# Routing of the mixture of depths inside the first cross attention, and a new order of side work in both

**Profile.** One profiled execution on the slowest core, in us unless ns is written; L12 is line 12 of the kernel. 1 busy time (PEld: TensorE's weight loads), 2 busy tenths in 40 slices (PEclk: granted clock), 3 DMA queues, 4 the chain that ended last, 5 costly groups with the idle time before them and its releaser, 6 DMA issues. The chain is left out here.

```text
span 2726.8 us, 44343 instructions
## 1 busy us (share of the span) xinstructions
PE 2324.1 (85%) x13938; PEld 1449.0 (53%) x13939; DVE 1431.7 (53%) x3865; ACT 1129.5 (41%) x2652; POOL 739.8 (27%) x852
## 2 busy tenths in 40 slices
PE   4999999789954488669999999967778689999998
PEld 2455555445542245323444333334446579999997
DVE  3766666234359235247777777444445643333333
ACT  1665666323311244127777777622222023333332
POOL 3111111132323222133222322033322233333333
PEclk8999999889976689879999999988887699999999
DMA  4232222100010430022222222010003612222221
GB/s 147 83 94 84 81 78 79 34 5 5 3 53 0 70 61 10 18 70 67 66 69 71 71 71 70 15 41 6 9 5 138 249 28 35 35 35 34 38 33 25
DMA packets 134893, 148.73 MB, mean 55 GB/s; under 512 B 25374, under 2 KB 119240, under 8 KB 134600
## 3 DMA queue, kind: packets, MB, share of 16 engines
q1 hardware_dynamic: 121048, 128.83, 15.8%
q0 software_dynamic: 13680, 17.84, 4.1%
HBM read 100.71 MB, written 46.01 MB: 54 GB/s over the span
## 5 line engine op out<-in xcount | busy, mean ns | idle before, releaser
L447 ACT ACTIVATE self_probs<-self_score_ps 128x512 f32<-128x512 f32 (+3 forms) x1024 | 481.1, 516 | 330.9 <-PE self_score_ps L768 169.3
L586 DVE TENSOR_REDUCE self_neg_max<-self_max_ps 128x1 f32<-128x512 f32 x512 | 329.0, 685 | 155.5 <-PE self_max_ps L754 149.6
L754 PE MATMUL self_max_ps<-self_k_stack,self_q_stack 96*128 96x512 bf16 (+3 forms) x1024 | 354.5, 351 | 37.5 <-DVE self_neg_max L583 17.7
L765 PE MATMUL self_score_ps<-self_q_stack,self_k_stack 99*128 99x512 bf16 (+3 forms) x1024 | 344.5, 344 | 1.6 <-ACT self_probs L447 1.6
L2211 ACT ACTIVATE x_stream<-experts_up_ps,experts_bias_now 128x128 f32<-128x128 f32 x568 | 162.0, 368 | 382.2 <-PE experts_up_ps L2432 382.2
L583 DVE CUSTOM_DVE_ANT_0 self_masked<-self_max_ps,self_later 128x128 f32<-128x128 f32 (+3 forms) x512 | 235.0, 488 | 119.3 <-PE self_max_ps L754 108.0
L2432 PEld LDWEIGHTS experts_up_ps<-experts_tileT,x_stream 128*128 128x128 f32 x2272 | 266.9, 193 | 5.2 <-issue 1.6
L2432 PE MATMUL experts_up_ps<-experts_tileT,x_stream 128*128 128x128 f32 x2272 | 267.3, 276 | 1.2 <-DVE x_stream L2348 1.2
L2442 PE MATMUL experts_down_ps<-experts_down,x_stream 128*128 x1136 | 256.8, 379 | 0.0
L779 PE MATMUL self_out_ps<-self_probs,self_values 128*32 128x512 f32 (+3 forms) x2048 | 231.8, 524 | 3.3 <-ACT self_probs L447 1.4
L2442 PEld LDWEIGHTS experts_down_ps<-experts_down,x_stream 128*128 128x128 f32 x1136 | 210.4, 190 | 25.7
(11 more groups left out here) (281 smaller groups left out, 3778.5 us busy)
## 6 DMA issues: line engine op xcount, KB each, us to landing
self_parts_dram<-self_parts SPq DMA_DIRECT2D x64, 384.0 KB, 2.4
self_q_stack<-self_parts_dram SPq DMA_DIRECT2D x384, 64.0 KB, 2.2
self_k_stack<-self_parts_dram SPq DMA_DIRECT2D x384, 64.0 KB, 2.3
experts_up<-moe_up_dram SPq DMA_DIRECT2D x8, 1024.0 KB, 8.3
experts_down<-moe_down_dram SPq DMA_DIRECT2D x8, 1024.0 KB, 10.6
x_stream<-x_dram SPq DMA_DIRECT2D x8, 512.0 KB, 8.3
expert_rows_dram<-experts_down SPq DMA_DIRECT2D x8, 512.0 KB, 6.2
out_dram<-x_stream SPq DMA_DIRECT2D x8, 512.0 KB, 8.5
```

Of the source, the lines that this page charges most:

```text
L447: act.activation(probs[:, i % 8, 0:w], score_ps[:, (16 * n + i) % 3, 0:w], ACT.Exp).then_inc(exp_done, 1)
L586: dve.tensor_reduce(neg_max[:, n % 2, t, h:h + 1], max_ps[:, i % 2, 0:w], AX, ALU.max, negate=True).then_inc(max_read, 1)
L754: last = pe.matmul(max_ps[:, i % 2, 0:w], q_stack[0:ROWS, h, P * t:P * t + P], k_stack[0:ROWS, h, 0:w], start=True, stop=True)
L765: last = pe.matmul(score_ps[:, m % 3, 0:w], k_stack[0:KROWS, head, P * j:P * j + P], q_stack[0:KROWS, head, S - w:S], start=True, stop=not ...
```

**Starting point.**

| | before |
|---|---|
| time, median of 3 (lowest to highest) | 2728.5 us (2728.2 to 2729.51) |
| profiled execution: its time, span of its trace | 2728.54 us, 2726.8 us |
| PE (TensorE) busy | 2324.1 us, 85% |
| DVE (VectorE) busy | 1431.7 us, 53% |
| ACT (ScalarE) busy | 1129.5 us, 41% |
| POOL (GpSimd) busy | 739.8 us, 27% |
| first copy by ScalarE for the router's choice, `depths_back` | 803.57 us |
| last `depths_squares` | 890.36 us |

**Computes.**

```python
# cross attention: q from layernorm(x), k and v from the context
logits = einsum('bhqd,bhkd->bhqk', qh, kh) * scale        # the second one adds the mask
out = einsum('bhqk,bhkd->bhqd', softmax(logits), vh)
x = x + (out.transpose(0, 2, 1, 3).reshape(8, 512, 256) @ wo + bo)

# mixture of depths
h = layernorm(x)
scores = h @ w_router
_, idx = top_k(scores, 128)                               # in order of score
x_sel = take_along_axis(h, idx[:, :, None], axis=1)
a = causal_attention(rmsnorm(x_sel, g1)) @ W_out.T        # 128 rows a batch
f = silu(h2 @ W1.T) * (h2 @ W2.T) @ W3.T                  # h2 = rmsnorm(x_sel + a, g2)
x = x + h.at[arange(8)[:, None], idx].set(x_sel + a + f)
```

**Modification.** The router leaves `mixture_of_depths` and becomes optional work of `cross_attention`, two batches behind the attention; what it leaves (`back`, `chosen`, `mean_sq`) sits in a `Routed` object that lives through both. The order of side work becomes one list, `order`, and half of a batch's output is now turned and normalised before the other half is multiplied. `k_blocks` has three buffers; `o_raw` one. The weights of the mixture of depths are loaded in the block that uses them.

```diff
-        k_blocks = sb("k_blocks", [P, 2, 2, 8, S2])
+        k_blocks = sb("k_blocks", [P, 3, 2, 8, S2])
-        o_raw = sb("o_raw", [P, 2, 4, S])
+        o_raw = sb("o_raw", [P, 4, S])
...
-        def quarter(b, s):
...
+        def order(b):
+            more, next2, last = b + 1 < B, b + 2 < B, b - 1 >= 0
+            choice = routed and b >= 2
+            steps = [("S", b, 0)]
+            steps += [("ob", b - 1, 0)] * last + [("M", b + 1, 0)] * more + [("xt", b + 2, 0)] * next2
+            steps += [("PV", b - 1, 1)] * last + [("xt", b + 2, 1)] * next2
+            steps += [("S", b, 1)]
+            steps += [("ot", b - 1, 2)] * last + [("M", b + 1, 1)] * more + [("sr", b - 2, 0)] * choice
+            steps += [("ot", b - 1, 3)] * last + [("q", b + 2, 0)] * next2
+            steps += [("S", b, 2)]
+            steps += [("q", b + 2, 1)] * next2 + [("M", b + 1, 2)] * more + [("ob", b - 1, 1)] * last + [("PV", b, 0)]
+            steps += [("e", b - 1, 0)] * last
+            steps += [("S", b, 3)]
+            steps += [("ot", b, 0)] + [("M", b + 1, 3)] * more + [("bk", b - 2, 0)] * choice + [("e", b - 1, 1)] * last
+            steps += [("ch", b - 2, 0)] * choice + [("ot", b, 1)] + [("v", b + 1, 0)] * more
+            return steps
...
+        closing = [("ob", B - 1, 0), ("PV", B - 1, 1)] + [("sr", B - 2, 0)] * routed + [("ot", B - 1, 2), ("ot", B - 1, 3), ("ob", B - 1, 1)]
+        closing += [("bk", B - 2, 0), ("ch", B - 2, 0)] * routed + [("e", B - 1, 0), ("e", B - 1, 1)]
+        closing += [("sr", B - 1, 0), ("bk", B - 1, 0), ("ch", B - 1, 0)] * routed
...
 # gpsimd
                 for b in range(B):
+                    if routed and b >= 2:
+                        add_normed(b - 2)
                     if b + 1 < B:
                         shift(b + 1, 0)
+                    if b + 2 < B:
+                        add_bias(b + 2)
+                    if b + 3 < B:
+                        spread_keys(b + 3)
+                    if b + 1 < B:
                         shift(b + 1, 1)
+                    if b + 3 < B:
+                        inverse_deviation(b + 3)
...
 # vector
+                def route_statistics(b):
+                    dve.wait_ge(x_done, 2 * b + 2)
+                    wait(dve, r_ln_aggr, TT * b)
+                    for t in range(TT):
+                        dve.bn_stats(r_stats[:, t], c.x[:, b, t]).then_inc(r_ln_stats, 1)
...
+                def route_scores(b):
+                    dve.wait_ge(r_ln_rstd, b + 1)
...
+                        dve.tensor_scalar(h[:, t], c.x[:, b, t], r_mean_var[:, t, 0:1], r_rstd[:, t:t + 1], ALU.subtract, ALU.mult).then_inc(h_done, 1)
...
+                        dve.scalar_tensor_tensor(product[:, t], h[:, t], 1.0, router_row[:], ALU.mult, ALU.mult,
+                                                 accum_out=score[:, t:t + 1]).then_inc(scored, 1)
+                def compare(b, tiles):     # counts of higher and of tied scores, as before, for some tiles
...
+                def choose(b):             # rank, then the one-hot pick, as before
...
                 for b in range(B):
+                    more, next3, choice = b + 1 < B, b + 3 < B, routed and b >= 2
+                    if choice:
+                        route_statistics(b - 2)
                     if more:
                         maxima(b + 1, 0)
+                    if choice:
+                        route_scores(b - 2)
                     if more:
                         maxima(b + 1, 1)
                     if b >= 1:
+                        normalise(b - 1, 2)
+                        normalise(b - 1, 3)
+                    if choice:
+                        compare(b - 2, (0, 1))
                     if more:
                         maxima(b + 1, 2)
+                    if choice:
+                        compare(b - 2, (2, 3))
+                        choose(b - 2)
                     if b >= 1:
+                        add(b - 1, 0)
+                    normalise(b, 0)
                     if more:
                         maxima(b + 1, 3)
+                    if next3:
+                        statistics(b + 3)
+                    if b >= 1:
+                        add(b - 1, 1)
+                    normalise(b, 1)
+                    if more:
                         valued(b + 1)
+                    if next3:
+                        layer_norm(b + 3)
...
 # mixture_of_depths: the routing block goes; its loads move to the block that uses them
+                sp.dma_start(wqkv[:], w_qkv.rearrange("(k p) n -> p k n", p=P)).then_inc(loaded, 16)
+                for i, gain in enumerate((gain1, gain2)):
+                    sp.dma_start(gains[:, i], gain).then_inc(loaded, 16)
...
+                pool.wait_ge(loaded, 16 * 3)
+                pool.tensor_scalar(wqkv[:, :, 0:D], wqkv[:, :, 0:D], HD ** -0.5, None, ALU.mult).then_inc(scaled, 1)
```

More of the change, by code:

```diff
@@ L812, in self_attention, with cross_attention @@
     nc.all_engine_barrier()
-def cross_attention(nc, c, name, w_q, w_k, w_v, w_o, bias_q, bias_k, bias_v, bias_o, ctx_t, ctx_twice, mask=None):
-    masked = mask is not None
+def cross_attention(nc, c, name, w_q, w_k, w_v, w_o, bias_q, bias_k, bias_v, bias_o, ctx_t, ctx_twice, mask=None, router=None):
+    masked, routed = mask is not None, router is not None
     made = []
@@ L859, in cross_attention @@
             with_mask = sb("with_mask", [P, 2, 2, 4, S2])
+        if routed:
+            router_row = sb("router_row", [P, D])
+            column, before = sb("column", [P, P]), sb("before", [P, P])
+            r_stats, r_mean_var = sb("r_stats", [P, TT, 6]), sb("r_mean_var", [P, TT, 2])
+            r_var_eps, r_rstd = sb("r_var_eps", [P, TT]), sb("r_rstd", [P, TT])
+            h = sb("h", [P, TT, D])
+            product = sb("product", [P, TT, D])
+            score = sb("score", [P, TT])
+            score_rows = sb("score_rows", [P, S])
+            above, tied = sb("above", [P, TT, S], BF16), sb("tied", [P, TT, P], BF16)
+            counts, rank = sb("counts", [P, TT, 3]), sb("rank", [P, TT])
+            pick = sb("pick", [P, TT, P])
+            squares = sb("squares", [P, D])
+            back, chosen, mean_sq = router.back, router.chosen, router.mean_sq
+            COUNTS = 3 * TT - 1
         general = ps("general", [P, 2, S])
@@ L907, in cross_attention @@
[L907 to L911, removed]
+        if routed:
+            router_loaded, router_ready = sem("router_loaded"), sem("router_ready")
+            r_ln_stats, r_ln_aggr, r_ln_eps, r_ln_rstd, h_done, h_added = (
+                sem(s) for s in ("r_ln_stats", "r_ln_aggr", "r_ln_eps", "r_ln_rstd", "h_done", "h_added"))
+            scored, sr_full, sr_copied, counted, ranked, picked = (
+                sem(s) for s in ("scored", "sr_full", "sr_copied", "counted", "ranked", "picked"))
+            bk_full, bk_copied, ch_full, ch_copied, sq_done = (
+                sem(s) for s in ("bk_full", "bk_copied", "ch_full", "ch_copied", "sq_done"))
@@ L912, in cross_attention @@
+        steps = opening + [step for b in range(B) for step in order(b)] + closing
+        uses = [step for step in steps if step[0] not in ("S", "M", "PV")]
         place = {use: m for m, use in enumerate(uses)}
@@ L934, in _ @@
                 sp.dma_start(out_bias[:], bias_o).then_inc(rest_loaded, 16)
+                if routed:
+                    sp.dma_start(router_row[:], router.weights).then_inc(router_loaded, 16)
                 for b in range(B):
@@ L1042, in _, with scores_copied, chosen_kept @@
                 queries(1, 1)
+                def scores_copied(b):
+                    act.wait_ge(sr_full, b + 1)
+                    wait(act, counted, COUNTS * b)
+                    act.activation(score_rows[:], general[:, bank("sr", b, 0)], ACT.Copy).then_inc(sr_copied, 1)
+                def chosen_kept(b):
+                    act.wait_ge(bk_full, b + 1)
+                    act.activation(back[:, b], general[:, bank("bk", b, 0)], ACT.Copy).then_inc(bk_copied, 1)
+                    act.wait_ge(ch_full, b + 1)
+                    act.activation(chosen[:, b], general[:, bank("ch", b, 0), 0:D], ACT.Copy).then_inc(ch_copied, 1)
+                    act.wait_ge(ch_copied, b + 1)
+                    wait(act, sq_done, b)
+                    act.activation(squares[:], chosen[:, b], ACT.Square, accum_out=mean_sq[:, 0, b:b + 1]).then_inc(sq_done, 1)
                 for b in range(B):
@@ L1046, in _ @@
                     if b >= 1:
+                        turned_back(b - 1, 0)
+                    if next2:
+                        transposed(b + 2, 0)
+                    if b >= 1:
                         copy_out(b - 1, 1)
                     if next2:
-                        transposed(b + 2, 0)
                         transposed(b + 2, 1)
                     exponentials(b, 1)
+                    if routed and b >= 2:
+                        scores_copied(b - 2)
```

(118 more changed lines are left out.)

297 lines of the change are left out of this document (70 added, 227 removed).

**Estimate beforehand.** TensorE was taken to bound the first cross attention, VectorE the router behind it. Savings of 70 us there and 33 us in the second cross attention sum to 103 us: 2,625 us predicted, between 2,595 and 2,662.

**Outcome.** Faster: a run takes 1.8% less time than it did.

| | before | after |
|---|---|---|
| time, median (lowest to highest), 4 runs each | 2728.35 us (2725.16 to 2729.51) | 2678.99 us (2674.09 to 2680.87) |
| ratio after to before, 95% interval | | 0.9819 (0.9806 to 0.9832) |
| profiled execution: time, span | 2728.54, 2726.8 us | 2679.13, 2677.0 us |
| first exponential of batch 0 to that of batch 7, first cross attention | 203.4 us | 224.5 us |
| from there to the first copy for the chosen rows | 143.7 us | 82.2 us |

The change is 49 us faster, about half of the 103 us that were forecast. The last three rows are read from ScalarE's timeline: 40.4 us come out of the first two blocks and 11.9 out of the second cross attention; 2.5 us are lost again in scattered places.

A forecast was written before the change was run, and what follows sets the result against it.

The forecast's parts named there:

- The routed batch was to stay near 30.5 us: First cross attention: with router work under it, a batch stays near 30.5 us, 6 us more in all.
- The danger that the forecast did name: VectorE, strictly in order, stretches routed batches to 45 us; second cross attention gains nothing; about 2,745 us; slower: 0.03.
- 28 us of routing: End of first cross attention: routing of the last two batches stays exposed, partly in series, an estimated 28 us.
- 15 us to pass until the next part starts: Start of the part after the router: 15 us exposed, as its weights now come after a barrier.
- 33 us were to come from the second cross attention: Second cross attention: period falls from 37.45 to 32.5 us, seven times 5, less little: 33 us saved.
- The key-block wait of 4.04 us: Second cross attention: TensorE idles 4.04 us a period for key blocks, which get a third buffer.
- the wait for a normalised output: Second cross attention: TensorE idles 2.24 us a period for a normalised output; the new order takes such waits away.

**Why the prediction was right in direction and wrong in size.**

The direction was right: **the kernel is 49 us faster because the routing of six batches is done under the first cross attention (31 us: with the new order alone, the router left behind the attention, the kernel took 2713.15 us) and because the new order shortens the second cross attention (the other 18 us).** The forecast gain of 103 us was about twice too large. In the traces the missing 54 us fall into four parts: 15.1 in the batches of the first cross attention, 14.9 between its last batch and the next part, 21.1 in the second cross attention, 2.5 scattered.

- *The routed batch was to stay near 30.5 us, 6 us more in all.* Batch 7 began 21.1 us late relative to batch 0, not 6. The forecast took the 2.9 us of TensorE's waits in a batch of 29.9 us as room that the new order would free. With the order alone the batch still took 29.9 us: old waits went, but new ones of 1.36 and 1.13 us came. With the router in it TensorE was busy for 30.0 us (29.5 in the forecast) and waited 0.83 and 1.05 us for VectorE, which makes 31.9 us; two of the four full routed batches took 33.6, where part of TensorE's work ran at the lower clock. These four batches account for 11.2 of the 21.1 us, batches 0 and 1, which carry no router work, for 5.2, and batch 6 for 4.7.
- A mechanism that the forecast didn't name made it worse: GpSimd's addition of h to the stream ran against one of VectorE's products in every batch (0.42 us became 2.57). It did so in the kernel before too, where its price was inside the router's 10.9 us of VectorE a batch; new is that TensorE's attention work now stands behind it. With the addition moved behind the products, and nothing else, the kernel took 2664.45 us, 15 to 17 us less than the change, and the full routed batches 31.35 us, all at full clock. The danger that the forecast did name, VectorE's strict order stretching the batches to 45 us, came in a smaller form: full routed batches took 31.9 to 33.6 us.
- *28 us of routing were to stay exposed at the end, and 15 us to pass until the next part starts.* With the 24.3 us that batch 7 took before, from its first exponential to its last output copy, that makes 67.3 us; measured were 82.2. Without the routing of the last two batches this stretch took 48.7 us, and the kernel was 37 us faster. So that routing costs 33.5 us here, not 28: TensorE takes its steps in order, so that batch 7's own transposes and output stood behind batch 6's scores and one-hot rows (waits of 6.31 and 4.63 us). The remaining 48.7 us were 39.3 in the forecast. Batch 7 still does the routing of batch 5, and with that alone it took 29.25 us to its last output copy (22.65 with the order alone); and the output projection and the addition behind that copy, about 7 us, had no term at all. The start of the next part was right in kind, slightly large: 12.3 us, with weights loaded after the barrier at 259 GB/s.
- *33 us were to come from the second cross attention, from 37.45 to 32.5 us a period.* This term fell short most. Measured 11.9 us in the change (14.4 with the order alone), at 34.16 us a period. The key-block wait of 4.04 us went as forecast. But the wait for a normalised output, which the forecast listed beside it, stayed at 2.68 us; and the addition of the output, now behind a maximum and a batch's statistics on VectorE, made a new wait of 2.45 us, after which TensorE's work ran slower (2.07 us for value rows that took 1.13). And the period was counted for all batches: the opening, not looked at, grew. TensorE stood still 12.76 us there, behind GpSimd's bias additions moved ahead of a layer norm's inverse deviation; batch 0 took 37.2 us for 30.8 and batch 1 41.8 for 36.7, so that 11.5 us of what the later batches gained were lost.
- Why the opening resisted a simple mend is shown too: with the inverse deviation put ahead, the layer norm's subtractions met the additions and took 6.90 us for 1.38; with the additions held back as well they took 1.39. How much of the kernel's time that brings was not settled (2670.69 us, interval of the ratio 0.9733 to 0.9815).

**What to carry to other kernels.**

When work moves under a busy engine, add its time on that engine in full; count waits there as room only where the trace of the new order alone shows them gone. Look in the trace before for instructions of the moved work that hold each other up: what delays only that work there can delay the busy engine in its new place, and here moving one wait cured it. For the last items of a pipeline, follow the chain engine by engine in program order, since work put ahead of the last item's own steps delays those too. A gain per period holds for the steady batches; the first ones need a look of their own.

**What was not expected of the hardware.**

A product of two operands on VectorE (128x256, 0.42 us) took 2.57 us while GpSimd ran an addition of 2.46 us. Four subtractions with one tensor input each (1.38 us together) took 6.90 us beside four GpSimd instructions that lasted 6.8 us together; their times, by tile:

```profile
L1159 DVE TENSOR_SCALAR crossx_xn<-x_stream,crossx_mean_var,crossx_rstd x4: 1142/1784/2429, 555.9 to 561.7; 128x256 f32<-128x256 f32 x4
```

The two longest are as long as one bias addition each and the shortest is about as long as one of the spreads, so VectorE seems to get in once between two of GpSimd's instructions. GpSimd's own times hardly moved (4.68 for 4.63 us). A maximum over values in PSUM that ran beside the spread of the keys for 0.5 us took 1.23 us, as those did that ran alone.

The Trainium skill, "SBUF — State Buffer", section "Who interferes with whom", says that `tensor_scalar` can enter a mode that takes the port which VectorE shares with GpSimd, and the subtractions agree with that. It also says that `tensor_reduce` never contends on this chip; the maximum's 1.23 us do not speak against it, but it read PSUM, and no row here shows a reduction of SBUF values beside GpSimd.
